# A decoder layer in one kernel: weights folded with the small matrix as the stationary side, and a mixture of experts written out expert by expert with gathers two ahead

## The edit

Preamble: `up` (32 columns) is now the stationary side and W_down moves, in eight matmuls of 256 columns for each of q, k, v; the result is copied by ScalarE and turned by four transposes. The mask work comes behind the first batch's q and k. ScalarE clears `kst` instead of VectorE. In the first batch two of the four rotations are done wholly by VectorE, the other two still with GpSimd. Mixture: the loops are written out; ids are listed two experts ahead into a buffer for all eight; rows are gathered two experts ahead, and ahead of the scatter; `part` has two buffers; ScalarE computes ReLU twice from PSUM, once to f32 and once rounded (`hid_h`); VectorE splits both w1 and w2, and GpSimd neither. The length of the products is the same. The diff, cut to its core:

```diff
+def turned_by_vector(s):
+
+    return s[0] == "qk" and s[1] == 0 and s[3] == 1
...
-            def project(i, bank):
+            def fold(i):
+
                 pe.wait_ge(down_loaded[i], 16)
+                for half in range(2):
+                    for j in range(4):
+                        pair = 4 * half + j
+                        last = nc.tensor.matmul(ps_p1[32 * j:32 * j + 32, i, half * C:(half + 1) * C], up[:, i, :],
+                                                down[i][:, pair * C:(pair + 1) * C], start=True, stop=True)
+                last.then_inc(prep_mm, 1)
+
+            def turn_weights(i):
+                pe.wait_ge(prep_raw, i + 1)
                 for ct in range(KT):
-                    for pair in range(PAIRS):
-                        at = ct * C + pair * 32
-                        last = nc.tensor.matmul(bank[:, at:at + 32], down[i][:, pair * C + ct * P:pair * C + ct * P + P],
-                                                up[:, i, :], start=True, stop=True)
-                last.then_inc(prep_mm, 1)
-
-            pe.wait_ge(mask_chain, 1)
-            for kt in range(TT):
-                last = nc.tensor.matmul(ps_st[:, 1, :], ones, lower_t[:, kt, :], start=(kt == 0), stop=(kt == TT - 1))
-            last.then_inc(mask_mm, 1)
-            pe.wait_ge(up_loaded, 32)
-            project(0, ps_p1[:, 0, :])
-            pe.wait_ge(mask_chain, 4)
-            nc.tensor.matmul(ps_o[:, 0:TT], ones, differs, start=True, stop=True).then_inc(mask_mm, 1)
-            project(1, ps_p1[:, 1, :])
-            pe.wait_ge(mask_chain, 7)
-            for kt in range(TT):
-                last = nc.tensor.matmul(ps_st[:, 1, kt * P:(kt + 1) * P], key_cols[:, kt, :], identb[:, :], start=True, stop=True)
-            last.then_inc(mask_mm, 1)
-            project(2, ps_st[:, 0, :])
+                    for half in range(2):
...
+            second = STEPS.index(("qk", 0, 1, 1)) + 1
+            pe.wait_ge(up_loaded, 32)
+            fold(0)
+            fold(1)
+            turn_weights(0)
+            fold(2)
+            turn_weights(1)
+            run(STEPS[:first], False)
+            turn_weights(2)
+            run(STEPS[first:second], False)
+            pe.wait_ge(mask_chain, 1)
...
+            run(STEPS[second:turn], False)
...
+                nc.scalar.activation(part, zero[:, :].unsqueeze(2).to_broadcast([P, 4, S]), ACT.Copy).then_inc(kst_zero, 1)
+
+            def raw(i):
                 act.wait_ge(prep_mm, i + 1)
+                nc.scalar.activation(folded[i], ps_p1[:, i, :], ACT.Copy).then_inc(prep_raw, 1)
...
-            act.wait_ge(small_loaded, 80)
-            for s in STEPS:
+
+            act.wait_ge(zero_made, 1)
+            clear(0)
+            clear(1)
+            raw(0)
+            clear(2)
+            raw(1)
...
+            nc.scalar.activation(wv[:, 0, :, :], turned[2].rearrange("p (a c) -> p a c", a=KT), ACT.Copy).then_inc(prep_hi, 1)
+            clear(3)
+            act.wait_ge(wc_loaded, 16)
...
+                step(s)
...
                         t, side, r = s[1:]
-                        if not is_cross(t):
+                        if turned_by_vector(s):
+                            a, b = xres[:, 0:2, :], xres[:, 2:4, :]
+                            a, b = (v.rearrange("p a c -> p (a c)") for v in (a, b))
+                            if side == 0:
+                                dve.wait_ge(rope_loaded, 16)
+                            nc.vector.tensor_tensor(out=a, in0=bank, in1=cosb, op=ALU.mult)
+                            ins = nc.vector.stream_shuffle(b, bank, [i ^ 8 for i in range(32)])
+                            ins.then_inc(m_free, 1)
+                            dve.wait_ge(m_free, M[s] + 1)
+                            link(nc.vector.tensor_tensor(out=b, in0=b, in1=sinb, op=ALU.mult))
+                            link(nc.vector.tensor_tensor(out=a, in0=a, in1=b, op=ALU.add))
+                            link(nc.vector.tensor_copy(qk_h[:, side, r, :], a))
+                            nc.vector.tensor_tensor(out=qk_l[:, side, r, :], in0=a, in1=qk_h[:, side, r, :].bitcast(F32),
+                                                    op=ALU.subtract).then_inc(q_vector, 1)
...
-            nc.vector.memset(kst[:, :, :, :].bitcast(F32), 0.0).then_inc(kst_zero, 1)
+            run(STEPS[:first])
+            low_qk(0)
+            low_qk(1)
+            run(STEPS[first:second])
+            dve.wait_ge(prep_hi, 3)
+            nc.vector.tensor_tensor(out=wv[:, 1, :, :], in0=turned[2].rearrange("p (a c) -> p a c", a=KT),
+                                    in1=wv[:, 0, :, :].bitcast(F32), op=ALU.subtract).then_inc(prep_lo, 1)
+            run(STEPS[second:third])
             dve.wait_ge(mask_loaded, 16)
             mask_link(nc.vector.tensor_scalar(out=lower_t[:, :, :], in0=mask_u8, scalar1=1.0, scalar2=None, op0=ALU.mult))
-            first = STEPS.index(("ln", 0)) + 1
-            run(STEPS[:first])
...
+            listed(0)
+            listed(1)
+            for e in range(2, E_N):
+                weights(e)
+                listed(e)
...
+                                                 in_=part[:, e % 2, c, :], in_offset=None, compute_op=ALU.add).then_inc(scattered, 16)
+
             pool.wait_ge(scores_stored, 16)
-            gather(0, 0)
-            def expert(e, q, nxt):
-                if nxt:
-                    gather(e + 1, 1 - q)
-                    low_w1(e + 1, 1 - q)
-                scatter(e, q)
-                pool.wait_ge(scattered, e * (16 * CT) + 16 * CT)
-                pool.sem_inc(part_free, 1)
-            with pool.Fori(0, E_N // 2 - 1) as i:
-                for q in range(2):
-                    expert(i * 2 + q, q, True)
-            expert(E_N - 2, 0, True)
-            expert(E_N - 1, 1, False)
+            gather(0)
+            gather(1)
+            for e in range(E_N):
+                if e + 2 < E_N:
+                    gather(e + 2)
+                scatter(e)
+            pool.wait_ge(scattered, 16 * CT * E_N)
...
+            def hidden(e, ft):
+                q, i = e % 2, e * FT + ft
+                if i >= 2:
+                    pe.wait_ge(relu_done, i - 1)
+                    pe.wait_ge(hid_high, i - 1)
...
-            def expert(e, q, nxt):
-                pe.wait_ge(w1_low, e + 1)
-                pe.wait_ge(w2_low, e * 2 + 2)
-                pe.wait_ge(t_free, e * KT + (2 + KT))
+
+            list_ids(0)
+            list_ids(1)
+            for k in range(KT):
+                turn_tokens(0, k)
+            for e in range(E_N):
+                pe.wait_ge(w_low, 4 * (e + 1))
+                pe.wait_ge(t_free, KT * (e + 1))
                 for ft in range(FT):
-                    hidden(e, q, ft)
+                    hidden(e, ft)
                     if ft >= 2:
-                        result(e, q, ft - 2)
-                    if nxt and ft == 3:
-                        list_ids(e + 1, 1 - q)
-                    if nxt and ft == FT - 1:
-                        turn_tokens(e + 1, 1 - q)
-                result(e, q, FT - 2)
-                result(e, q, FT - 1)
-            list_ids(0, 0)
-            turn_tokens(0, 0)
-            with pe.Fori(0, E_N // 2 - 1) as i:
-                for q in range(2):
-                    expert(i * 2 + q, q, True)
-            expert(E_N - 2, 0, True)
-            expert(E_N - 1, 1, False)
+                        result(e, ft - 2)
+                    if e + 2 < E_N and ft == 2:
+                        list_ids(e + 2)
...
-                    if nxt and 2 <= ft <= 5:
-                        high_w(e + 1, 1 - q, ft - 2)
-                    if nxt and ft == FT - 1:
-                        high_tokens(e + 1, 1 - q)
-            act.wait_ge(in_loaded, 32)
-            high_tokens(0, 0)
-            with act.Fori(0, E_N // 2 - 1) as i:
-                for q in range(2):
-                    expert(i * 2 + q, q, True)
-            expert(E_N - 2, 0, True)
-            expert(E_N - 1, 1, False)
+                    i = e * FT + ft
+                    act.wait_ge(g_ready, i + 1)
+                    if i >= 2:
+                        act.wait_ge(hid_low, i - 1)
+                    nc.scalar.activation(relu[:, i % 2, :], ps_h[:, i % 2, :], ACT.Relu, bias=b1[:, e, ft:ft + 1]).then_inc(relu_done, 1)
+                    if i >= 4:
+                        act.wait_ge(y_ready, i - 3)
+                    nc.scalar.activation(hid_h[:, i % 4, :], ps_h[:, i % 2, :], ACT.Relu, bias=b1[:, e, ft:ft + 1]).then_inc(hid_high, 1)
+                    if e + 1 < E_N and 1 <= ft <= 4:
+                        high_w(e + 1, ft - 1)
+                    if e + 1 < E_N and ft >= FT - KT:
+                        high_tokens(e + 1, ft - (FT - KT))
...
+            def low_w(e, part):
+                q = e % 2
+                dve.wait_ge(w_high, 4 * e + part + 1)
+                if part < 2:
```

(103 more changed lines are left out.)

303 lines of the change are left out of this document (159 added, 144 removed).

## The computation

```python
# x, ctx: (8, 512, 256) f32; mask: one key mask over 512 context positions
x = x + attn(layernorm(x), causal)      # 16 heads of 16; q, k, v = (x @ W_down) per head @ W_up,
                                        # half of each q and k head rotated (rope)
x = x + xattn(layernorm(x), ctx, ctx, mask)
xf = layernorm(x).reshape(4096, 256)
scores = softmax(xf @ router_w + router_b)          # 8 experts
G, idx = top_k(scores.T, 512)                        # each expert takes its 512 best tokens
toks = xf[idx]
h1 = relu(toks @ w1[e] + b1[e])                      # 256 -> 1024, per expert
eo = (h1 @ w2[e] + b2[e]) * G
x = x + zeros.at[idx].add(eo)                        # contributions summed by token
```

## Baseline

| What | Value |
|---|---|
| measured, median of 3 | 1380.5 us |
| profiled execution, its time / its span | 1383.41 us / 1381.6 us |
| TensorE, VectorE, ScalarE, GpSimd busy | 85%, 76%, 46%, 40% of the span |
| first 70 us: TensorE / VectorE busy | 39.18 us / 30.54 us |
| search for the tokens, 1060 to 1120 us: TensorE busy / granted clock | 7.16 us / 0.50 |
| listing of one expert's ids, turning of its tokens on TensorE | 0.90 us (32 matmuls), 1.91 us (8) |
| rotation on GpSimd, per piece: two products, a copy, a difference | 1.28, 1.28, 0.62, 1.26 us |
| mask work on VectorE, longest pieces | 1.16, 1.22, 2.29, 2.28 us |
| bias and weighting of one expert's result on VectorE | 1.43 us for four adds, 9.1 us for all 32 products |

### Its profile

One profiled execution on the slowest core, in us unless ns is written; L12 is line 12 of the kernel. 1 busy time (PEld: TensorE's weight loads), 2 busy tenths in 40 slices (PEclk: granted clock), 3 DMA queues, 4 the chain that ended last, 5 costly groups with the idle time before them and its releaser, 6 DMA issues. The chain is left out here.

```text
span 1381.6 us, 22503 instructions
## 1 busy us (share of the span) xinstructions
PE 1173.7 (85%) x7628; PEld 709.5 (51%) x7628; DVE 1051.1 (76%) x2766; ACT 635.2 (46%) x1288; POOL 557.5 (40%) x727
## 2 busy tenths in 40 slices
PE   6479999999999999999999999999972129898994
PEld 6345555455455554444545454443431028787884
DVE  5358888888888888898989898887825847578872
ACT  0005455555545555665666666665641003343330
POOL 4555754755648342323233242302013014556552
PEclk9758999999999999999999999998995559999997
DMA  5323515324335344242434434141016003445322
GB/s 163 69 62 85 113 42 124 87 67 108 77 97 127 92 103 117 69 108 62 108 88 97 101 98 109 48 93 47 17 31 188 0 16 85 100 123 137 92 34 29
DMA packets 90408, 117.94 MB, mean 85 GB/s; under 512 B 13057, under 2 KB 60161, under 8 KB 90178
## 3 DMA queue, kind: packets, MB, share of 16 engines
q1 hardware_dynamic: 84162, 108.12, 30.5%
q0 software_dynamic: 6144, 8.52, 3.7%
HBM read 48.76 MB, written 16.91 MB: 48 GB/s over the span
## 5 line engine op out<-in xcount | busy, mean ns | idle before, releaser
L686 ACT ACTIVATE probs<-ps_st 128x512 f32<-128x512 f32 (+3 forms) x1024 | 477.1, 517 | 345.5 <-PE ps_st L567 340.6
L585 PE MATMUL ps_p<-kst,qst 63*128 63x512 f32 (+3 forms) x1024 | 384.3, 439 | 11.3 <-DVE mx L756 8.2
L567 PE MATMUL ps_st<-qst,kst 64*128 64x512 f32 (+3 forms) x1024 | 359.5, 421 | 15.5 <-ACT probs L686 14.1
L754 DVE TENSOR_REDUCE mx<-ps_p 128x1 f32<-128x512 f32 x512 | 322.8, 680 | 22.7 <-PE ps_p L585 21.8
L567 PEld LDWEIGHTS ps_st<-qst,kst 64*128 64x128 f32 x1024 | 166.4, 189 | 266.5 <-ACT probs L686 205.0
L756 DVE CUSTOM_DVE_ANT_0 ps_p<-ps_p,tri 128x128 f32<-128x128 f32 (+3 forms) x512 | 238.4, 513 | 15.7 <-PE ps_p L585 12.7
L553 PE MATMUL ps_o<-probs,vals 128*32 128x512 f32 (+3 forms) x2048 | 234.3, 530 | 13.7 <-POOL probs L459 13.7
L585 PEld LDWEIGHTS ps_p<-kst,qst 63*128 63x128 f32 x1024 | 172.5, 191 | 40.7 <-DVE mx L756 17.1
L406 POOL TENSOR_SCALAR lnw<-mv 128x4 f32<-128x4 f32 x24 | 4.7, 198 | 345.0 <-DVE mv L742 344.9
L459 POOL TENSOR_SCALAR_AFFINE_SELECT probs<-probs 128x512 f32<-128x512 f32 x128 | 79.2, 634 | 90.0 <-ACT probs L686 89.6
L1096 PE MATMUL moe_ps_y<-moe_w,moe_hid_h 128*128 128x256 f32 x512 | 101.5, 297 | 9.8 <-DVE moe_hid_l L1282 9.8
(11 more groups left out here) (188 smaller groups left out, 1933.4 us busy)
## 6 DMA issues: line engine op xcount, KB each, us to landing
qst<-qk_h SPq DMA_DIRECT2D x64, 256.0 KB, 4.4
kst<-qk_h SPq DMA_DIRECT2D x64, 256.0 KB, 5.0
qst<-qk_l SPq DMA_DIRECT2D x32, 256.0 KB, 5.2
kst<-qk_l SPq DMA_DIRECT2D x32, 256.0 KB, 4.8
moe_w1r<-in_w_dram SPq DMA_DIRECT2D x8, 1024.0 KB, 5.1
moe_w2r<-in_w_dram SPq DMA_DIRECT2D x8, 1024.0 KB, 8.0
xin<-in_x_dram SPq DMA_DIRECT2D x8, 512.0 KB, 4.0
xres<-in_x_dram SPq DMA_DIRECT2D x8, 512.0 KB, 3.9
```

Source lines behind the costliest of these rows:

```text
L567: last = nc.tensor.matmul(out, kst[rows, t % 2, pair, kt * P:(kt + 1) * P], qst[rows, t % 2, pair, lo:S], start=True, stop=not masked)
L585: last = nc.tensor.matmul(ps_p1[:, i % 3, 0:keys], qst[rows, t % 2, pair, qt * P:(qt + 1) * P], kst[rows, t % 2, pair, 0:keys], start=True ...
L686: nc.scalar.activation(probs[:, kt, j, 0:n], ps_st[:, i % 2, 0:n], ACT.Exp, scale=float(DH) ** -0.5).then_inc(exp_done, 1)
L754: nc.vector.tensor_reduce(mx[:, g % 2, at:at + 1], bank, AX.X, ALU.max).then_inc(max_done, 1)
```

## A guess before measuring

TensorE was taken to pace the mixture once waits for fetches and VectorE were removed. From 1380.5 us, 24 came off for the experts and 7 for the preamble, giving 1349.5; another microsecond for the clock made 1348, range 1337 to 1361.

## On the chip

Run time went down by 3.2%.

The new kernel takes 1335.07 us (median of four, 1332.98 to 1336.71), the old one 1379.6 us in the runs beside it (1377.85 to 1381.19): a ratio of 0.9677 (95% interval 0.9656 to 0.9697), 44.5 us less.

The account below looks back on a forecast made before the run.

Parts of the forecast that it names:

- TensorE paces the experts once nothing holds it up: Mixture: without waits TensorE sets the pace, 22.6 us an expert as in the last one, where the eight took 28.7 each.
- GpSimd's split of w1 held VectorE up: Mixture: VectorE waits where GpSimd splits w1, as in the 5.36 us of one copy to hid_h; the change removes this.
- The mask chain: Preamble: the mask's reductions, 2.29 us each, and their chain of about 13 us precede the first row maxima, returning most savings.
- The other side: Mixture, strongest rival: gathers and scatters hold VectorE, 25 us grow to 30, mask chain eats preamble's gain; 1386 us, slower 0.03.
- The preamble at 7 us: Preamble: net gain counted at 7 us, from an earlier first q and the rotations, less what the mask chain gives back.
- the first q should start some 12 us earlier: Preamble: wide moving sides halve three folds of 7 us each and mask work leaves the front; q some 12 us earlier.
- The order of the preamble's stages at some 1.5 us: Preamble: mask work no longer stands in front; counted within the some 12 us for the first q, without its own size.
- The rotations at 8 us: Preamble: two engines rotating save some 8 us more, before the mask chain gives most of that back.
- The experts at 205 us: Mixture: 8 x 22.6 + 7 x 2.8 + 2 for low clock, 202.5, plus 3 for transitions; 205 against 229.7 us.
- All that the experts had above TensorE's own pace was called waiting: Mixture: beyond 22.6 us and 2.8 us of ids and turning, the rest of 28.7 us per expert is waiting, all removed.
- The first expert "starts as before": Start of the mixture: the first expert starts as before, so no gain or loss was counted there.
- 1 us that had been allowed for the clock: Whole kernel: fewer stretches at the half clock may give another microsecond, taking 1349.5 to 1348 us.

## Afterwards

### Why the prediction was right in direction and short in size

**Main cause.** Most of the 44.5 us comes from the mixture, where eight experts on TensorE went from 229.7 to 197.6 us. Two brakes were taken off at once. In the old kernel's experts TensorE waited 11.1 us for gathered rows and 9.8 us for `hid_l` from VectorE, and the same products ran some 11 us longer, at a mean granted clock of 0.95 against 0.99. Each brake alone was enough for most of the loss. With the ids and rows fetched only after the scatter again and the tokens turned late, both as in the old kernel, the kernel took 1357.77 us against 1335.07, and an expert 27.7 to 29.9 us from end to end instead of 24.8. With the fetches behind the scatter and the turnings left early it took 1382.51 us, as long as the old kernel. With the fetches left two ahead but GpSimd splitting w1 and VectorE copying `hid_h` again, it took 1358.67 us. 22.7 and 23.6 us add to 46, more than the 30 us by which the whole mixture, with its search, is shorter: the waits lay over each other, and either one left in would have kept some 23 us of the gain away. The second main part, 16.5 us, comes from the preamble.

**What held.**

- TensorE paces the experts once nothing holds it up. Its idle time in them went from 21.1 to 1.1 us, and the new weight on ScalarE (79 to 115 us busy) and VectorE (161 to 123) stays under its 196.5. Put at 17 us of an expert each, the two carry 14.4 and 15.3.
- GpSimd's split of w1 held VectorE up. With it alone put back the kernel took 1352.42 us; an operation of 0.35 us on VectorE lasted 4.94.
- The mask chain gives part of the preamble's gain back. The last rotation ended 29 us earlier (68.5 to 39.5), the first row maxima only 16.4. The 12.6 us between were put at 13.
- The other side, VectorE held by gathers and scatters for 30 us per expert, did not come: GpSimd's 52 indirect transfers in that stretch left VectorE's low parts at 0.69 us.

**What failed.**

- *The preamble at 7 us; it gave 16.5.* The sum was 12 us for an earlier first q and 8 for the rotations, less the 13 of the mask chain. The step that failed first is "the first q should start some 12 us earlier": it started 17.9 us earlier (40.70 to 22.84). The folds are not what was missed. They were to be halved, which is 10.5 us for three of 7, and with the narrow folds alone put back q started 10.4 us later (33.28) and the kernel took 1347.62 us, 12.6 more. That they agree is in part luck. A fold became 3.6 times shorter, 7.0 to 1.94 us, for its eight products go to four different groups of 32 output partitions and overlap: their rows start 0.087 us apart, where other rows of 256 columns start 0.12 us apart at a granted clock of 1.00 and 0.21 at 0.50. The Trainium skill, page "TensorE: Matmul & The Clock Gate", section "Part 3: Packing small matmuls — row/col tiling", tells of small products that run side by side when their outputs start at different groups of 32 partitions, and gives a speedup of 2.38 for three; the trace agrees in kind, with 0.087 us between rows against 0.12 to 0.21. But four transposes are new behind each fold (1.12, 1.12 and 0.60 us), and q waits for loads and tokens.
- *The order of the preamble's stages at some 1.5 us; with the clearing it gave 7.4.* This is what was missed of the first q, the rest of the 17.9 us (40.70 to 33.28): the order of the stages and the clearing by ScalarE, for which the sum had what it left above the folds' 10.5. With narrow folds in the new order the first fold started 2.8 us earlier (14.05 to 11.21), without the mask's products in front; and q followed at once on the last fold, where the first tokens and their split had taken 5.5 us (35.15 to 40.70).
- *The rotations at 8 us; they gave 11.1.* From the start of the first to the end of the last it was 24.8 us and is 15.0, and the other 1.3 us are products for q that ran faster (the first took 0.77 us and takes 0.47). With all four rotations shared with GpSimd again the kernel took 1342.04 us, 7.0 more.
- *The experts at 205 us; they took 197.6.* Three terms were too large. Turning the tokens was put at 1.91 us, read from a row at a granted clock of 0.53, behind a wait for rows; in the new kernel the clock is 1.00 there, a transpose takes 272 ns for 474, and the two halves take 0.44 us each: 7.2 us in seven experts. 3 us were added for transitions that cost nothing: VectorE's additions and weighting fit beside the next expert's first products. One of the seven lists of ids, 0.9 us, now lies ahead of the stretch. Some 3.5 us went the other way and had no term: an expert with its list and turning took 24.8 us, where 22.6 and 0.90 and 0.88 make 24.4, and the first took 26.8, where these and the 2 for the low clock make 26.4.
- *All that the experts had above TensorE's own pace was called waiting.* Of the 32.1 us gained only 20 were idle time of TensorE; some 11 were products at the lower clock, which the sum priced at 1 us.
- *The search at no change; it was 4.1 us shorter.* The split of the first w1 on GpSimd lay in the search, and one step of it took 5.70 us instead of 1.57. The diff and the trace of before both had this, and the sum left it out.
- *The first expert "starts as before"; it came 6.3 us later after the one-hots.* VectorE's four splits stood beside GpSimd's gather descriptors. With those splits held until the rows had been gathered the kernel took 1330.05 us, and the first expert came 4.7 us sooner after the one-hots.

Together: 9.5 us in the preamble, some 7.5 in the experts and 4.7 around the search too little, against 6.3 for the first expert and 0.4 at the end left out, and 1 us that had been allowed for the clock: 14 us, about a microsecond more than the 13 us between 1348 and 1335.

### To carry to other kernels

Take a loop's fetches out from behind its own scatter, and read the old ring by adding its links in order (here 27.7 to 29.9 us against 24.8 us of work): a ring a few us longer than the work costs that much on every turn, and moving its consumer earlier makes it longer (some 33 us here). Where two engines share access to SBUF, look for short operations with one very long instance, such as 4.30 us for eight elements: one engine's bulk work beside the other's critical chain can cost up to its full length, 4.1 us in the search, and eight such splits cost 17.4 us in all. When small products are regrouped, look at the output partitions that they go to, and price the new order of the stages by itself: here it was worth 7.4 us beside the 10.4 of the folds. Take a product's time from a row at the clock that it will have.

### What the runs showed of the hardware

- VectorE and GpSimd hold each other up both ways. A split on GpSimd (4.5 to 4.7 us) stretched VectorE operations of 0.17, 0.35 and 0.43 us to 4.30, 4.94 and 4.16. Four splits on VectorE stretched one gather descriptor on GpSimd from 0.96 to 5.25 us, and in four other runs to between 5.18 and 5.58; two splits made 1.81 and 2.78. Not every descriptor suffers so: with the splits held back, three descriptors beside the same four took 0.95, 1.06 and 1.97 us. The same operations of 128x512 with both inputs in SBUF took 0.69 us in quiet and 1.63 to 1.66 beside GpSimd in the new preamble's rotations.
- Eight f32 products of 256 columns with 32 output partitions each, in four groups of partitions, took 1.94 us; the 32 rows of 32 columns that they replace took 7.0.
- TensorE's transposes of 128x128 in f32 took 474 ns after a wait for rows, at a granted clock of 0.50, and 272 ns in the run of products, at 1.00; the granted clock of the whole stretch of experts was 0.95 with the waits and 0.99 without.
- At the start of the program rows can be as long as at the half clock although the granted clock reads 1.00: the transposes of the new preamble took 421 ns up to 19.6 us, and 272 ns from 20.84 on. With the narrow folds the products for q still ran at the slow rate, the first in 0.77 us at 33.28; with the wide ones the first took 0.47 us at 22.84. Why is not shown.
- The landing of the first expert's last gathered rows took 5.1 us beside a load of 2 MB of weights and 1.8 us without it; the runs differ in the splits too.
